# Norms in halves, expert rows ahead of the routing, and a reordered low-rank layer in one fused model kernel

## What was changed

Norms: variances, the power on POOL and its rows are signalled per half; both low parts are made on VectorE; layers that can start on the first half do. Expert layers: units 0 and 1 are projected ahead of the logits, into banks of their own. Low-rank layer: four rows are made beside the routing, four between the tables, the masks are made of wide passes on VectorE, W2 is applied once to the sum of the two slots, and the last step is done per half.

```diff
 def norm_tensor_vars(pe, k, banks=VAR_BANKS):
     for half in range(2):
...
-    last.then_inc(k.var_ready, 1)
+        last.then_inc(k.var_ready, 1)
 def norm_tensor_rows(pe, k, banks=(2, 3)):
-    pe.wait_ge(k.rstd_ready, 1)
     for half in range(2):
+        pe.wait_ge(k.rstd_ready, half + 1)
 def norm_vector_low(dve, k):
-    cols = slice(HALF, 2 * HALF)
...
+    for half in range(2):
+        cols = slice(half * HALF, (half + 1) * HALF)
...
-            norm_gpsimd_rstd(pool, k)
+            norm_gpsimd(pool, k)
-            norm_gpsimd_low(pool, k)
 # expert layers, TensorE
-            pe.wait_ge(k.h_hi_ready, 2)
-            pe.wait_ge(k.h_lo_ready, 2)
             for j in range(units):
                 project(j)
-                if j == 0:
+                if j == 1:
                     route()
-                if j == done_at:
+                    clear_y(0)
+                    if shared:
+                        add_y(0)
+                elif j == 2:
                     turn_weights()
-                if j >= 1:
+                    clear_y(1)
+                    if not shared:
+                        add_y(0)
+                    add_y(1)
+                elif j > 2:
                     add_y(j - 1)
 # low-rank layer, TensorE
+            for n in range(4):
+                make_row(n)
             pe.wait_ge(parts_ready, 1)
...
+            for n in range(4):
+                make_table(2 * n)
+                make_table(2 * n + 1)
+                make_row(4 + n)
             pe.wait_ge(row_lo_ready, len(rows))
-            pe.wait_ge(am_ready, 4 * len(rows))
...
+                        elif n == 1:
+                            add_a2(j - 1, 0, s)
+                        elif half == 1:
+                            add_a2(j - 1, 1, s)
+                            add_y(b * 2, 0, s)
+                        else:
+                            add_a2(j - 1, 1, 1 - s)
+                            add_y(b * 2 - 1, 1, 1 - s)
 # low-rank layer, VectorE
+            def mask_factors(half, n):
...
+                for w in range(2):
+                    for out, rows_of in ((am_hi[w][n], am_hi[w][1]), (am_lo[w][n], am_lo[w][1])):
+                        dve.tensor_tensor(out[:, :, cols], f32(rows_of[:, :, cols]), by, ALU.mult).then_inc(am_ready, 1)
...
+                        if n == 1:
+                            pair = b * 2 + half
+                            dve.wait_ge(x2_lo_ready, j + 1)
+                            dve.tensor_tensor(act32[1][:, :], act32[0][:, :], act32[1][:, :], ALU.add)\
+                                .then_inc(summed, 1)
...
+                        if n == 1:
+                            dve.wait_ge(sum_hi_ready, pair + 1)
+                            need(dve, y_done, pair)
+                            dve.tensor_tensor(sum_lo[:, :], act32[1][:, :], f32(sum_hi[:, :]), ALU.subtract)\
+                                .then_inc(sum_lo_ready, 1)
+                        if static(b) and b == 0 and half == 0:
+                            mask_factors(1, n)
```

More of the change, by code:

```diff
@@ L187, in norm_vector_low @@
 def norm_vector_low(dve, k):
-    cols = slice(HALF, 2 * HALF)
-    dve.wait_ge(k.h_hi_ready, 2)
-    dve.tensor_tensor(k.h_lo[:, :, cols], k.cen[:, :, cols], f32(k.h_hi[:, :, cols]), ALU.subtract)\
-        .then_inc(k.h_lo_ready, 1)
+    for half in range(2):
+        cols = slice(half * HALF, (half + 1) * HALF)
+        dve.wait_ge(k.h_hi_ready, half + 1)
+        dve.tensor_tensor(k.h_lo[:, :, cols], k.cen[:, :, cols], f32(k.h_hi[:, :, cols]), ALU.subtract)\
+            .then_inc(k.h_lo_ready, 1)
 def norm_vector(dve, k, parts=True):
@@ L201, in norm_vector, with norm_gpsimd @@
         norm_vector_low(dve, k)
[L204 to L218, removed]
-    norm_gpsimd_rstd(pool, k)
-    if parts:
-        norm_gpsimd_low(pool, k)
+def norm_gpsimd(pool, k):
+    for half in range(2):
+        tiles = slice(4 * half, 4 * half + 4)
+        pool.wait_ge(k.var_copied, half + 1)
+        pool.tensor_tensor(k.rstd[:, tiles], k.var[:, tiles], k.minus_half[:, :].to_broadcast([P, 4]), ALU.pow)\
+            .then_inc(k.rstd_ready, 1)
 def rank(dve, chain, k, out, values, n, tiles=TILES):
@@ L443, in project @@
                 pe.wait_ge(w_lo_ready, b + 1)
-                for out, at, ready, free in ((g_ps, 0, g_ready, silu_ready), (u_ps, D, u_ready, gated_ready)):
-                    if j > 0:
+                if j < 2:
+                    pe.wait_ge(k.h_hi_ready, half + 1)
+                    pe.wait_ge(k.h_lo_ready, half + 1)
+                for out, at, ready, free in ((g_ps(j), 0, g_ready, silu_ready), (u_ps(j), D, u_ready, gated_ready)):
+                    if j > 1:
                         pe.wait_ge(free, j)
@@ L461, in route, with clear_y @@
                 last.then_inc(f.logits_ready, 1)
+            def clear_y(half):
+                if half == 1:
+                    pe.wait_ge(silu_ready, 2)
+                    pe.wait_ge(gated_ready, 2)
                 for c in range(CH):
-                    for half in range(2):
-                        pe.matmul(y[c][half][:, :], k.zeros[:, 0:P], k.zeros[:, :], start=True, stop=False)
+                    pe.matmul(y[c][half][:, :], k.zeros[:, 0:P], k.zeros[:, :], start=True, stop=False)
             def turn_weights():
@@ L537, in _ @@
                 gate_of(j)
-                if j == 0:
-                    if not weighted[0]:
-                        high(0)
[L541 to L546, removed]
+                if j == 1:
+                    if shared:
+                        high(1)
+                    score()
+                elif j == 2:
+                    copy_rows()
+                    if not shared:
+                        high(0)
+                        high(1)
+                    high(2)
+                elif j or shared:
                     high(j)
@@ L591, in _ @@
             for j in range(units):
+                if j == 2 and not shared:
+                    weigh(0)
+                    low(0)
                 gate_up(j)
-                if j == 0:
-                    if not weighted[0]:
-                        low(0)
+                if j == 1:
+                    if shared:
+                        low(1)
                     if bias is not None:
@@ L600, in _ @@
                     route_vector(dve, chain, k, f)
[L601 to L604, removed]
+                elif j or shared:
+                    if j == 2 and not shared:
+                        weigh(1)
+                        low(1)
                     if weighted[j]:
@@ L664, in xattn_phase @@
     probs = [k.sb(f"{tag}_probs{s}", [P, 2, S], F32) for s in range(3)]
-    if normed:
-        q_sq = k.sb(f"{tag}_q_sq", [P, S], F32)
-    else:
+    if not normed:
         s_masked = k.sb(f"{tag}_s_masked", [P, 2, S], F32)
@@ L2024, in lora_phase @@
     raw = k.sb("l_raw", [P, WEND], F32)
-    w_hi = [k.sb(f"l_w_hi{s}", [P, WEND], F32R) for s in range(2)]
-    w_lo = [k.sb(f"l_w_lo{s}", [P, WEND], F32R) for s in range(2)]
+    w_hi, w_lo = [k.sb("l_w_hi0", [P, WEND], F32R)], [k.sb("l_w_lo0", [P, WEND], F32R)]
+    routing = k.at
+    w_hi.append(k.sb("l_w_hi1", [P, WEND], F32R))
+    w_lo.append(k.sb("l_w_lo1", [P, WEND], F32R))
     early = k.at
@@ L2031, in lora_phase @@
     late = k.at
-    k.at = early
+    k.at = routing
     rw = k.sb("l_rw", [P, CH, experts], F32)
@@ L2057, in lora_phase @@
     masked = k.sb("l_masked", [P, CH, HALF], F32)
-    products = k.at
     x2_hi = [k.sb(f"l_x2_hi{n}", [P, HALF], F32R) for n in range(2)]
     x2_lo = [k.sb(f"l_x2_lo{n}", [P, HALF], F32R) for n in range(2)]
+    k.at = k.ctx32_at
+    sum_hi, sum_lo = k.sb("l_sum_hi", [P, HALF], F32R), k.sb("l_sum_lo", [P, HALF], F32R)
     k.at = loop
     small_raw = k.sb("l_small_raw", [P, SMALL_END], F32)
[L2064 to L2068, removed]
     mask = [k.cen, k.sq]
@@ L2093, in lora_phase @@
     logits_ps = k.bank[7][:, 0:TILES * experts].rearrange("p (t e) -> p t e", e=experts)
-    tables = [mask[0][:, 0, :], mask[0][:, 1, :], mask[1][:, 0, :], mask[1][:, 1, :], diff[:, 0, :], diff[:, 1, :],
-              weight_row[:, 0, :], weight_row[:, 1, :]]
-    rows = [(w, c, half) for w in range(2) for c in range(CH) for half in range(2)]
+    tables = [(0, mask[0][:, 0, :]), (1, mask[0][:, 1, :]), (4, diff[:, 0, :]), (5, diff[:, 1, :]),
+              (6, weight_row[:, 0, :]), (7, weight_row[:, 1, :]), (2, mask[1][:, 0, :]), (3, mask[1][:, 1, :])]
+    rows = [(w, c, half) for half in range(2) for w in range(2) for c in range(CH)]
+    row_bank = (4, 5, 2, 3, 6, 7, 4, 5)
     units = blocks * 4
@@ L2139, in _, with make_row, make_table @@
             last.then_inc(logits_ready, 1)
+            def make_row(n):
+                w, c, half = rows[n]
+                if n >= 6:
+                    pe.wait_ge(row_lo_ready, n - 5)
+                cols = slice(half * HALF, (half + 1) * HALF)
+                for f in range(CH):
```

(162 more changed lines are left out.)

136 lines of the change are left out of this document (81 added, 55 removed).

## The computation

```python
probs = jax.nn.softmax(logits); rw, sel = jax.lax.top_k(probs, K); rw = rw / rw.sum(...)
base1, base3 = x @ W1.T, x @ W3.T
a1_all, a3_all = einsum('th,erh->ter', x, A1), einsum('th,erh->ter', x, A3)
for k in range(K):
    mask = jax.nn.one_hot(sel[:, k], nE)
    x1 = base1 + einsum('ter,efr->tf', mask[:, :, None] * a1[:, None, :], B1)
    x3 = base3 + einsum('ter,efr->tf', mask[:, :, None] * a3[:, None, :], B3)
    x2 = jax.nn.silu(x1) * x3
    lora2 = einsum('ter,ehr->th', mask[:, :, None] * a2[:, None, :], B2)   # a2 from x2 @ A2.T
    out = out + (x2 @ W2.T + lora2) * rw[:, k:k + 1]
```

## Baseline

| | us |
|---|---|
| median of three runs | 2000.05 (1997.1 to 2004.99) |
| the profiled execution, its own time | 2009.0 |
| span of that execution | 2007.2 |
| TensorE matmul busy | 1754.4 (87%) |
| VectorE busy | 1175.6 (59%) |
| ScalarE busy | 813.7 (41%) |
| POOL busy | 471.2 (23%) |

### Its profile

How to read it: one execution, slowest core, us unless ns; L and a number is a source line. 1 busy time by engine, 2 the same in 40 slices (tenths; PEclk the granted TensorE clock), 3 DMA queues, 4 the chain that set the end, 5 groups by cost and what they waited for, 6 DMA issues and landing times. The chain is left out here.

```text
span 2007.2 us, 28310 instructions
## 1 busy us (share of the span) xinstructions
PE 1754.4 (87%) x9779; PEld 1427.2 (71%) x9792; DVE 1175.6 (59%) x2346; ACT 813.7 (41%) x1692; POOL 471.2 (23%) x341
## 2 busy tenths in 40 slices
PE   3369988999997999997877876699988999979998
PEld 3357866999996788886544434488868999867886
DVE  4644446888883444445565523655547888645444
ACT  1223336777773333332433422122116666523332
POOL 0011217545541122223200002544520000012221
PEclk7679998999997999999856675799989999969999
DMA  2003322000001121211000010000012000004332
GB/s 78 0 24 122 111 76 88 2 1 2 1 2 32 43 68 58 69 58 51 1 5 3 4 39 16 16 16 32 16 47 80 2 2 2 23 13 140 108 111 69
DMA packets 25580, 81.85 MB, mean 41 GB/s; under 512 B 4794, under 2 KB 5690, under 8 KB 24676
## 3 DMA queue, kind: packets, MB, share of 16 engines
q1 hardware_dynamic: 24724, 78.90, 12.2%
q10 hardware_dynamic: 720, 1.18, 0.2%
HBM read 78.58 MB, written 1.48 MB: 40 GB/s over the span
## 5 line engine op out<-in xcount | busy, mean ns | idle before, releaser
L555 POOL TENSOR_TENSOR f_w_lo<-f_raw,f_w_hi 128x768 fp32r<-128x768 f32 x74 | 139.4, 1884 | 812.6 <-ACT f_w_hi L497 812.6
L78 PE MATMUL psum<-h_hi,f_w_hi 128*128 128x512 f32 x592 | 242.4, 409 | 25.8 <-issue 15.5
L80 PE MATMUL psum<-h_lo,f_w_hi 128*128 128x512 f32 x592 | 239.1, 404 | 0.0
L79 PE MATMUL psum<-h_hi,f_w_lo 128*128 128x512 f32 x592 | 238.6, 403 | 0.0
L573 DVE TENSOR_TENSOR f_gated<-f_silu,psum 128x512 f32<-128x512 f32 x148 | 101.7, 687 | 220.8 <-PE psum L80 220.8
L512 ACT ACTIVATE f_a_hi<-f_act 128x512 fp32r<-128x512 f32 x142 | 89.8, 632 | 326.2 <-DVE f_act L582 326.2
L587 DVE TENSOR_TENSOR f_a_lo<-f_act,f_a_hi 128x512 fp32r<-128x512 f32 x142 | 98.4, 693 | 99.1 <-ACT f_a_hi L512 99.1
L78 PEld LDWEIGHTS psum<-h_hi,f_w_hi 128*128 128x128 f32 x592 | 115.1, 194 | 54.8 <-issue 17.9
L80 PEld LDWEIGHTS psum<-h_lo,f_w_hi 128*128 128x128 f32 x592 | 114.5, 193 | 28.8
L79 PEld LDWEIGHTS psum<-h_hi,f_w_lo 128*128 128x128 f32 x592 | 114.6, 194 | 27.6
L78 PE MATMUL psum<-f_a_hi,f_w_hi 128*128 128x512 f32 x296 | 119.5, 404 | 8.4 <-DVE f_a_lo L587 8.4
(11 more groups left out here) (369 smaller groups left out, 4727.3 us busy)
## 6 DMA issues: line engine op xcount, KB each, us to landing
f_raw<-in_f_w SPq DMA_DIRECT2D x74, 384.0 KB, 3.1
f_spread<-f_stored_rows SPq DMA_DIRECT2D x31, 512.0 KB, 4.4
x_raw<-in_x_w SPq DMA_DIRECT2D x8, 768.0 KB, 4.6
l_raw<-in_l_w SPq DMA_DIRECT2D x7, 768.0 KB, 4.2
x_raw<-in_x_w SPq DMA_DIRECT2D x8, 640.0 KB, 4.4
f_spread<-f_stored_rows SPq DMA_DIRECT2D x4, 448.0 KB, 4.4
f_spread<-f_stored_rows SPq DMA_DIRECT2D x4, 384.0 KB, 4.0
f_spread<-f_stored_rows SPq DMA_DIRECT2D x4, 320.0 KB, 4.1
```

What stands on the lines that cost most here:

```text
L78: pe.matmul(out, w_hi, v_hi, start=first, stop=False)
L79: pe.matmul(out, w_lo, v_hi, start=False, stop=False)
L80: return pe.matmul(out, w_hi, v_lo, start=False, stop=last)
L555: pool.tensor_tensor(w_lo[b % 2][:, :], raw[b % 2][:, :], f32(w_hi[b % 2][:, :]), ALU.subtract)\
```

## Measured

Faster: a run takes 2.5% less time than it did.

The changed kernel took 1951.81 us (median of four runs, 1947.47 to 1953.42) against 2002.52 us for the kernel before, timed on the same chip: a ratio of 0.9745, 95% interval 0.9713 to 0.9776. The head of the page after: span, and busy time, share and instructions of each engine.

What follows compares the result with a forecast made beforehand. It took low-rank rows held by VectorE rounds to bound the low-rank start and TensorE to pace the loop. Savings of 25 + 14 + 4 + 8 + 4 = 55 us gave 1945 us, range 1922 to 1966.

Steps and rivals of the forecast that it cites:

- The start of the low-rank layer: Low-rank layer, turn of the routing parts to first projection: 46.0 us falls to some 15 us, 31 us less.
- 6 us paid back by mask passes: Low-rank loop: mask passes moved into it hold the first units, about 6 of the 31 us, leaving 25 us.
- the other norms: Norms outside the three expert layers: starting on one half of the norm brings 4 us in all.
- The loop: Low-rank loop: W2 on summed slots drops 84 matmuls, 19 us; 5 us given back, so 14 us less.
- 5 us given back: Low-rank loop: new VectorE and ScalarE passes for the sum and its two parts, less hidden by TensorE, cost 5 us.
- the way to a slower result that the forecast named: VectorE limits the loop, units waiting 2 us or more; later logits cost 4 us per layer: about 2015 us, slower 0.02.
- The tail by halves: End of the low-rank layer: doing the tail per half hides one round of adding and splitting, 4 us.
- Expert layers: Three expert layers: starting on one half brings about 4 us, later logits cost some; 2.5 us per layer, 8 us.

## Afterwards

### Why the prediction was right in the sum, and where its terms were not

The main cause of the gain is the start of the low-rank layer. Between the layer's first matmul and the loop's first projection lay 87.3 us before and 50.5 us after: 36.8 of the 55.6 us by which the profiled execution became shorter (the median fell by 50.7, from 2002.52 to 1951.81 us). With the old low-rank layer put back into the changed kernel, that layer took 295.2 us instead of 260.6. The forecast of 1945 us with a range of 1922 to 1966 held, with terms that erred in both directions; that the sum came within 7 us is partly luck, as the loop brought some 10 us less than forecast and the norms about as much more, part of it perhaps spread.

- **The start of the low-rank layer, forecast at 31 us less up to the first projection and 6 us paid back by mask passes.** The mechanism was right: eight rows, each held 4.27 us by its split and its mask products, became eight groups of matmuls with no such round trip. From the turn of the routing parts it measured 32.7 us (46.0 to 13.3). Another 4.2 us, counted in the forecast only among the other norms, came ahead of the turn (41.3 to 37.1 us): the squares of the norm no longer stood behind the loads of the layer (they began 4.7 us after the layer's first matmul instead of 7.2), and the norm went by halves (waiting for both halves put 2.4 us back into this layer, 1.0 us of it ahead of the turn). With the rows made after the tables again, but everything else kept, the start took 61.2 us: to hide them behind the routing and the tables is worth 10.8 us. The larger part remains without it: the rows then followed each other every 1.40 us instead of every 4.27, which is 23 us in eight. What the move of half the masks into the loop saved at the start was not tested by itself. In the loop that move cost some 6 us, as forecast: so much longer was the way from the weighting of the first unit to that of the fifth with W2 applied per slot and the masks in the loop (31.4 us) than in the kernel before (25.3 us).

- **The loop, forecast at 14 us less: 19 us of matmuls dropped, 5 us given back. This is the term that was mis-sized.** With W2 applied per slot again the loop took 202.9 us, with W2 on the sum of the slots 198.8: 4.1 us. Over five steady blocks of the loop the sum brought 2.8 us (137.3 to 134.6), where the 60 matmuls dropped there are worth 13.7. The forecast saw the new passes but priced them as a small give-back and took VectorE's pass lengths from the loop before. They did not stay: the weighting pass, which reads both operands from SBUF, went from 0.85 to 1.69 us on average, because POOL's 2.4 us addition used to run while VectorE waited for TensorE (67.9 us of idle time ahead of the product) and now, with 11.1 us left, runs beside the weighting. With POOL's addition cut to a few columns and the new passes kept, the weighting took 0.97 us, the loop 185.7 us, the five steady blocks 123.7 us, which is the full worth of the dropped matmuls, and TensorE was busy for all of a 90 us stretch. That POOL held back VectorE's masking through their common buffer is ruled out: in the changed loop the masking never waited. So the way to a slower result that the forecast named, VectorE becoming the limit of the loop, did happen, but it took back most of one term instead of turning the sign.

- **The tail by halves, forecast at 4 us less: 0.9 to 2 us less.** From the last split of x2 to the next layer it took 16.9 us before, 18.0 us with the old low-rank layer put back, and 16.1 us after. From the first matmul of the last step, which six W2 matmuls of the last sum now stand behind, it took 10.0, 11.1 and 11.3 us. Neither shows the 4 us.

- **Expert layers, forecast at 8 us less: 5.9 us less.** The forecast expected about 4 us from the earlier start and a loss from later logits. The last layer did start its projection 3.65 us earlier (20.1 to 16.4 us), and waiting for both halves again put 2.7 us back into the three layers, all of it in the last one. The order itself is worth nothing measurable: with the logits after one unit again the three layers together took 0.9 us less, and TensorE waited 6.0 us for the routing instead of 6.7 (5.9 in the kernel before). The 8-expert layer, 316.6 us in the one trace of the kernel before, took 309.1 to 312.4 us in all the others, whatever their order or norms; where that comes from stays open.

- **The other norms, forecast at 4 us less: 9.3 us less in the quantised layer and the two attention layers.** Waiting for both halves again put 4.3 us back in these three, a little under half of it; in attention 3 even that (1.0 us) is within the spread. For the rest there is one trace of the kernel before, and attention 3, for one, lasted between 247.1 and 252.3 us in executions in which its code was the same; it stays open whether that rest is gain or spread.

The Trainium skill (SBUF — State Buffer, section "SBUF: two separate sides") says that a VectorE operation with two SBUF inputs and a POOL operation that reads SBUF hold a port pair in turn, each for its whole instruction, while the other blocks. The trace agrees: each weighting pass that met POOL's addition, 24 of the 28, ended 0.54 to 0.56 us after POOL's end, the others took 0.69 us, and the product with PSUM beside the same addition kept its 0.69 us.

### What to carry to other kernels

Before counting dropped matmuls as time, count the idle time of the next engine: a loop in which VectorE waited 67.9 us had room for two more VectorE passes per pair of units (some 0.7 us each, 14 pairs), but that idle time was also where POOL's work ran unseen. A short operation that is made one at a time, with a split and a mask behind each, costs its round trip and not its work: with room in PSUM for several of them and wide mask passes at the end, rows that had come every 4.27 us came every 1.40. And in a kernel of many layers, compare by layer, and know each layer's own spread: here one layer of the same code varied by 16 us between executions, more than most of the effects measured.

### What the runs showed of the hardware

The rotary layer's length follows the granted clock of TensorE, which differed between executions of the same code: 0.71 to 0.72 on average over the layer where it took 257 to 260 us, 0.80 where it took 243.7 and 243.9 us. Two stretches of 24 us at the same place of the layer, in the changed kernel and in the one with the logits after one unit (busy us and count of TensorE's matmuls, its weight loads, VectorE, ScalarE and POOL; then granted clock, DMA share, GB/s):

```profile
1019.11:1043.11 24.00, 20.46 (x164) 10.90 (x161) 12.21 (x11) 11.01 (x12) 0.00 (x0) 0.50 0.02 5
```

```profile
1016.90:1040.90 24.00, 16.82 (x206) 9.83 (x202) 16.47 (x15) 13.66 (x16) 0.00 (x0) 0.96 0.02 5
```

In the first the engine stayed at the level of 1.2 GHz and did 164 matmuls, in the second it was almost throughout at 2.4 GHz and did 206; the layer took 260.0 and 243.7 us. In both the stretch ahead, with a granted clock of 0.50 and 0.61, had TensorE busy for 16 to 17 of 24 us. Why the clock rose in one execution and not in the other, the traces do not show.
